# A four-layer transformer kernel: a new table of steps, and maximum's scores and key scores always in one interleaved round

## The diff under test

`pe_scores_apart` goes, and every half step with a `now` or a `then` is one interleaved round. The tables of steps are new: some side jobs lie one to four half steps earlier or later, for batch 0 up to three earlier, and for batches 4 to 7 the end is laid out anew. The preparation of the ternary weight on VectorE is cut into four parts and laid into half steps -10 to -7; the conversion of batch 0's mask goes from GpSimd to VectorE and ahead of the norm's application. The dummy matmuls that keep TensorE busy are fewer at the start (28 and 24 for 64, 8 for 10 per step), and 48 new ones come before the last batch's transposes for the router. A first exponential on ScalarE loads its table early, and the waits for a bank of PSUM that another job had are also kept where a job moves to one of the scores' banks.

```diff
--- before.py
+++ after.py
@@ -72,7 +72,7 @@
 BEFORE_PROBS = [0 if n < 4 else CHUNK_NO[ORDER[n - 4].kind, ORDER[n - 4].b, ORDER[n - 4].c] + 1 for n in range(len(ORDER))]
 
 
-CONTEXT_AT = {8 * b + (1 if b == 7 else 3): b for b in range(1, NB)}
+CONTEXT_AT = {8 * b + (2 if b == 7 else 3): b for b in range(1, NB)}
 
 
 def values_place(kind, b, c):
@@ -84,15 +84,17 @@
 
 
 
-PE_SLOT = {"wb": -6, "wa": 2, "T_A": -32, "T_B": 4, "wo": 36, "had": 5, "wv": 22, "T_F": 39, "T_q": 7, "tern": 8, "f1_0": 40,
-           "wk": 10, "f1_1": 43, "T_R": 59, "lg": 60, "f1_2": 44, "T_C": 13, "f1_3": 45, "wq": 14,
-           "f2_0": 48, "f2_1": 48, "f2_2": 50, "f2_3": 51, "f2_4": 51, "f2_5": 51, "f2_6": 53, "f2_7": 54}
-VE_SLOT = {"wb": -28, "stA": -34, "apA": -33, "x1": 2, "apB": 3, "y": 36, "apF": 37, "quant": 5, "qcap": 6, "yf": 54,
-           "apG": 55, "yq": 8, "stR": 57, "apR": 58, "stC": 10, "apC": 11, "lgc": 60}
-AC_SLOT = {"wb": -6, "qA": -32, "vC": 22, "hbT": 4, "zT": 39, "qT": 7, "kC": 10, "xrT": 59, "g0": 43, "xcT": 13, "g1": 45,
+PE_SLOT = {"wb": -5, "wa": 0, "T_A": -32, "wv": 18, "wo": 35, "T_B": 3, "had": 4, "T_F": 39, "T_q": 6, "tern": 8, "f1_0": 40,
+           "T_R": 58, "f1_1": 42, "lg": 59, "f1_2": 43, "wk": 12, "T_C": 13, "f1_3": 45, "wq": 14,
+           "f2_0": 46, "f2_1": 50, "f2_2": 52, "f2_3": 53, "f2_4": 53, "f2_5": 53, "f2_6": 54, "f2_7": 54}
+VE_SLOT = {"wb0": -10, "wb1": -9, "wb2": -8, "wb3": -7, "stA": -35, "mask": -32, "apA": -34, "x1": 0, "apB": 2, "y": 35,
+           "quant": 4, "qcap": 5, "apF": 37, "yf": 54, "apG": 55, "yq": 8, "stR": 56, "apR": 57, "stC": 10, "apC": 11,
+           "lgc": 59}
+AC_SLOT = {"wb": -5, "qA": -32, "vC": 18, "hbT": 3, "zT": 39, "qT": 6, "xrT": 58, "g0": 42, "kC": 12, "xcT": 13, "g1": 45,
            "qC": 14}
-PO_SLOT = {"rsA": -34, "xb": -33, "rsB": 2, "rsF": 36, "yb": 37, "rsG": 54, "aff": 55, "x2": 8, "rsR": 57, "rsC": 10,
+PO_SLOT = {"rsA": -35, "xb": -34, "rsB": 0, "rsF": 35, "yb": 37, "rsG": 54, "aff": 55, "x2": 8, "rsR": 56, "rsC": 10,
            "xe": 12, "mk": -21}
+ONCE = ("wb", "wb0", "wb1", "wb2", "wb3", "mask")
 MOVED = {}
 
 
@@ -101,19 +103,19 @@
         MOVED[job, b] = step
 
 
-move(0, T_q=6, qT=6, qcap=5, tern=7, yq=7, x2=7, wk=8, kC=8, stC=8, rsC=8, apC=9, T_C=10, xcT=10, wq=11, qC=11,
-     stA=-32, rsA=-32, apA=-31, xb=-31, T_A=-30, qA=-30, wv=19, vC=19)
+move(0, stA=-32, rsA=-32, apA=-31, xb=-31, T_A=-30, qA=-30, wa=2, x1=2, rsB=2, apB=2, T_q=5, qT=5, qcap=4, tern=6, yq=6,
+     x2=6, wk=7, kC=7, stC=7, rsC=7, apC=8, T_C=8, xcT=8, wq=8, qC=8, xe=9)
 move(1, stA=-9, rsA=-9, apA=-8, xb=-8, T_A=-7, qA=-7, mk=-10)
-move(4, f2_2=111, f2_3=111, f2_4=112, f2_5=112, f2_6=113, f2_7=113, f2_0=111, f2_1=111, yf=113, rsG=113, apG=114, aff=114,
-     stR=116, rsR=116, apR=117, T_R=122, xrT=122, lg=123, lgc=123)
-move(5, wo=114, y=114, rsF=114, apF=115, yb=115, T_F=116, zT=116, f1_0=117, f1_1=118, g0=118, f1_2=119, f1_3=120, g1=120,
-     f2_0=121, f2_1=121, f2_2=121, f2_3=122, f2_4=122, f2_5=122, f2_6=123, f2_7=123, yf=124, rsG=124, apG=125, aff=125,
-     stR=126, rsR=126, apR=127, T_R=128, xrT=128, lg=129, lgc=129)
-move(6, wv=113, vC=113, wo=124, y=124, rsF=124, apF=125, yb=125, T_F=126, zT=126, f1_0=127, f1_1=128, g0=128, f1_2=129,
-     f1_3=130, g1=130, f2_0=131, f2_1=131, f2_2=132, f2_3=132, f2_4=132, f2_5=133, f2_6=133, f2_7=133, yf=133, rsG=133,
-     apG=134, aff=134, stR=135, rsR=135, apR=136, T_R=139, xrT=139, lg=140, lgc=140)
-move(7, wa=112, x1=112, rsB=112, apB=113, T_B=114, hbT=114, had=115, quant=115, qcap=115, T_q=116, qT=116, tern=117, yq=117,
-     x2=117, wk=118, kC=118, stC=118, rsC=118, apC=119, T_C=120, xcT=120, wq=121, qC=121, xe=121, wv=124, vC=124, wo=134,
+move(4, f2_0=111, f2_1=111, f2_2=112, f2_3=112, f2_4=112, f2_5=113, f2_6=113, f2_7=113, yf=114, rsG=114, apG=115, aff=115,
+     stR=117, rsR=117, apR=118, T_R=121, xrT=121, lg=122, lgc=122)
+move(5, wo=114, y=114, rsF=114, apF=115, yb=115, T_F=117, zT=117, f1_0=118, f1_1=120, g0=120, f1_2=121, f1_3=122, g1=122,
+     f2_0=124, f2_1=124, f2_2=125, f2_3=125, f2_4=126, f2_5=126, f2_6=127, f2_7=127, yf=127, rsG=127, apG=128, aff=128,
+     stR=129, rsR=129, apR=130, T_R=131, xrT=131, lg=132, lgc=132)
+move(6, wv=116, vC=116, wo=124, y=124, rsF=124, apF=125, yb=125, T_F=128, zT=128, f1_0=129, f1_1=130, g0=130, f1_2=131,
+     f1_3=132, g1=132, f2_0=133, f2_1=133, f2_2=133, f2_3=133, f2_4=134, f2_5=134, f2_6=134, f2_7=134, yf=135, rsG=135,
+     apG=136, aff=136, stR=137, rsR=137, apR=138, T_R=139, xrT=139, lg=140, lgc=140)
+move(7, wa=112, x1=112, rsB=112, apB=112, T_B=113, hbT=113, had=114, quant=114, qcap=114, T_q=115, qT=115, tern=116, yq=116,
+     x2=116, stC=117, rsC=117, apC=117, T_C=118, xcT=118, wq=119, qC=119, xe=118, wk=120, kC=120, wv=124, vC=124, wo=134,
      y=134, rsF=134, apF=135, yb=135, T_F=136, zT=136, f1_0=137, f1_1=137, f1_2=137, f1_3=137, g0=137, g1=137, f2_0=138,
      f2_1=138, f2_4=139, f2_5=139, f2_2=140, f2_3=140, f2_6=141, f2_7=141, yf=141, rsG=141, apG=142, aff=142, stR=143,
      rsR=143, apR=144, T_R=145, xrT=145, lg=146, lgc=146)
@@ -124,7 +126,7 @@
 
 
 def due(slots, step):
-    return [(job, b) for job in slots for b in (BATCHES if job != "wb" else [0]) if step_of(slots, job, b) == step]
+    return [(job, b) for job in slots for b in (BATCHES if job not in ONCE else [0]) if step_of(slots, job, b) == step]
 
 
 def ahead(slots, job, other, b):
@@ -142,7 +144,7 @@
            "T_F": ("m1", "z_T_copied", 1, 1), "f1_0": ("m1", "gelu_done", 4, 1), "f1_2": ("m1", "gelu_done", 4, 3),
            "f2_0": ("m1", "yf_ready", 1, 1), "wa": ("v", "x1_ready", 1, 1), "wo": ("v", "y_ready", 1, 1),
            "f1_1": ("v", "gelu_done", 4, 2), "f1_3": ("v", "gelu_done", 4, 4)}
-OTHER_BANK = {("T_F", 7): "k0", ("f1_0", 7): "k1", ("f1_2", 7): "r0", ("f1_3", 7): "r1"}
+OTHER_BANK = {("f1_3", 6): "r1", ("T_F", 7): "k0", ("f1_0", 7): "k1", ("f1_2", 7): "r0", ("f1_3", 7): "r1"}
 
 
 def bank_name(job, b):
@@ -155,9 +157,9 @@
 
     names = list(PE_SLOT)
     found = {}
-    for bank in ("m0", "m1", "v"):
+    for bank in ("m0", "m1", "v", "r0", "r1", "k0", "k1"):
         jobs = [(step_of(PE_SLOT, job, b), names.index(job), job, b) for job in PE_BANK
-                for b in (BATCHES if job != "wb" else [0]) if bank_name(job, b) == bank]
+                for b in (BATCHES if job not in ONCE else [0]) if bank_name(job, b) == bank]
         if bank == "m1":
             jobs += [(step_of(PE_SLOT, "wb", 0), names.index("wb"), "wb", 0)]
         if bank == "v":
@@ -208,6 +210,7 @@
         ident = sb("ident", [P, P])
         ident_b = sb("ident_b", [P, P], BF16)
         half_neg = sb("half_neg", [P, QT])
+        first_exp = sb("first_exp", [P, QT])
         st6 = {k: sb(f"st6_{k}", [P, QT, 6]) for k in "ABCFGR"}
         mv = {k: sb(f"mv_{k}", [P, QT, 2]) for k in "ABCFGR"}
         var_eps = {k: sb(f"var_eps_{k}", [P, QT]) for k in "ABCFGR"}
@@ -384,7 +387,7 @@
                 eng.wait_ge(max_taken, 2 * len(ORDER))
             elif bank_name(job, b) in ("k0", "k1"):
                 eng.wait_ge(bias_added, 2 * len(C_ORDER))
-            elif (job, b) in TURN:
+            if (job, b) in TURN:
                 name, count = TURN[job, b]
                 eng.wait_ge(norm_done if name == "norm_done" else S[name], count)
 
@@ -476,25 +479,6 @@
                 ins_then.then_inc(max_scores, 1)
             if now is not None:
                 ins_now.then_inc(scores_ready, 1)
-
-        def pe_scores_apart(pe, now, then, half):
-            pe_wait_maximum(pe, then, half)
-            if then.kind == A:
-                for n in range(2):
-                    pe_mask(row_scores[:, n, :], then, 0)
-            for t in range(QT):
-                for j in heads_of(group(then, half)):
-                    ins_then = pe_maximum_scores(then, j, t)
-            ins_then.then_inc(max_scores, 1)
-            pe_wait_scores(pe, now, half)
-            if now.kind == A:
-                for n in range(2):
-                    pe_mask(key_scores[:, n, :], now, 1)
-            pe.wait_ge(max_added, half_number(now, half) + 1)
-            for t in range(QT):
-                for j in heads_of(group(now, half)):
-                    ins_now = pe_scores(now, j, t)
-            ins_now.then_inc(scores_ready, 1)
 
         def pe_maximum_rows(pe, q, half):
             n = half_number(q, half)
@@ -595,6 +579,9 @@
             if job[:3] == "f2_":
                 pe_f2(pe, b, *divmod(int(job[-1]), 4), job == "f2_7")
             if job == "T_R":
+                if b == NB - 1:
+                    pe.wait_ge(max_added, 2 * len(ORDER))
+                    pe_keep_busy(48, ps_r)
                 pe.wait_ge(ln_done["R"], b + 1)
                 pe_transposes(ps_m[0], nrm["R"], ident, S["xr_T"])
             if job == "lg":
@@ -608,19 +595,17 @@
         def ps_m0_bf16(i):
             return ps_m[0][:, 0:256].bitcast(BF16)[:, i * P:(i + 1) * P]
 
-        def pe_keep_busy(count):
```

(62 more changed lines are left out.)

## What the kernel has to compute

```python
# x, ctx: 8 x 256 x 256, float32; bias: 8 x 16 x 256 x 256; mask: 8 x 1 x 256 x 256
x = x + _L0_xattn_ref(_layernorm(x), ctx, ctx, mask, W, b)              # 16 heads of 16, masked, softmax, projection
x = x + _L0_ffn_ref(_layernorm(x), weight)                              # Hadamard, 4-bit quantised x, ternary weight
x = x + _L1_xattn_ref(_layernorm(x), ctx, bias, Wq, Wk, Wv, Wo, W1, b1, W2, b2, g1, be1, g2, be2)
x = x + _L1_ffn_ref(_layernorm(x), Wr, W1, b1, W2, b2)                  # 8 experts, each takes its 512 best of 2048 tokens
...
def _L0_xattn_ref(q, k, v, padding_mask, W, b):
    scores = einsum('bhqd,bhkd->bhqk', split(q), split(k)) / sqrt(16)
    scores = where(padding_mask == 0, -1e9, scores)
    return merge(softmax(scores) @ split(v)) @ W.T + b
...
def _L1_xattn_ref(x_q, x_kv, bias, ...):
    scores = einsum('bhqd,bhkd->bhqk', split(x_q @ Wq.T), split(x_kv @ Wk.T)) / sqrt(16) + bias
    x = x_q + merge(softmax(scores) @ split(x_kv @ Wv.T)) @ Wo.T
    h = gelu(layer_norm(x, g1, be1) @ W1.T + b1)                        # 256 -> 1024
    return layer_norm(x + h @ W2.T + b2, g2, be2)                       # 1024 -> 256
```

## Where the time went without the edit

| | |
|---|---|
| median of 3 runs | 1023.83 us |
| the profiled execution | 1025.06 us, its span 1023.0 us |
| PE busy | 860.6 us, 84% |
| DVE busy | 671.0 us, 66% |
| ACT, POOL busy | 388.8 us, 461.5 us |
| chain that ended last | PE 53%, DVE 28%, issue 8%, ACT 5% |

### Profiler output for the unedited kernel

The page is one execution under the profiler, slowest core; times in us unless marked ns, Lnnn a source line. Parts: engine busy times, 40 slices in busy tenths (PEclk is TensorE's granted clock), DMA queues, the critical chain, the costliest instruction groups (busy, mean ns, idle before and its releaser), DMA issues.

```text
span 1023.0 us, 18009 instructions
## 1 busy us (share of the span) xinstructions
PE 860.6 (84%) x7149; PEld 622.7 (61%) x7149; DVE 671.0 (66%) x1500; ACT 388.8 (38%) x595; POOL 461.5 (45%) x404
## 2 busy tenths in 40 slices
PE   4999977878998998999899978977723299999995
PEld 3556644455565565565565656755522289999985
DVE  3455478787798699699599477473247566666441
ACT  0222133325424524523523514432210066666662
POOL 4433435445346436436435333151221247777752
PEclk8999899999999999999999988979665589999998
DMA  5501443424434434434424334340032025555541
GB/s 187 200 24 45 191 164 130 156 98 151 154 120 149 144 115 149 139 118 146 150 80 149 131 113 174 115 145 1 21 112 73 21 64 140 148 135 133 134 74 21
DMA packets 47696, 120.57 MB, mean 118 GB/s; under 512 B 4736, under 2 KB 33920, under 8 KB 39424
## 3 DMA queue, kind: packets, MB, share of 16 engines
q1 hardware_dynamic: 41472, 111.06, 31.8%
q0 software_dynamic: 6144, 8.39, 4.6%
HBM read 111.05 MB, written 8.39 MB: 117 GB/s over the span
## 4 chain that ended last, share of the span: by engine, by line
PE 53%; DVE 28%; issue 8%; ACT 5%; POOL 2%; DMA 2%; SPq 1%; POOLq 0%; DVEq 0%; ACTq 0%
PE row_scores L434 8%; PE ps_v L522 6%; PE row_scores L1276 5%; PE ps_m L540 4%; DVE probs L675 4%; PE ps_v L1293 3%; PE ps_r L1293 3%; DVE row_scores L652 3%; DVE row_max L645 3%; PE key_scores L450 3%; PE ps_v L404 2%; PE key_scores L454 2%; DVE attnT_C L684 2%; PE ps_r L504 2%; DVE attnT_A L684 2%
## 5 line engine op out<-in xcount | busy, mean ns | idle before, releaser
L959 POOL TENSOR_TENSOR probs<-probs 128x512 f32<-128x512 f32 x128 | 162.6, 1272 | 127.0 <-ACT probs L829 65.1
L829 ACT ACTIVATE probs<-probs 128x1024 f32<-128x1024 f32 x64 | 67.6, 1057 | 257.4 <-DVE probs L675 257.3
L652 DVE CUSTOM_DVE_ANT_0 row_scores<-row_scores,bias_q 128x256 f32<-128x256 f32 x256 | 100.8, 456 | 69.6 <-PE row_scores L434 69.5
L826 ACT ACTIVATE probs<-key_scores 128x1024 f32<-128x1024 f32 x64 | 65.5, 1024 | 154.6 <-PE key_scores L450 154.6
L645 DVE TENSOR_REDUCE row_max<-row_scores 128x4 f32<-128x1024 f32 x64 | 78.1, 1221 | 44.1 <-PE row_scores L434 44.0
L675 DVE TENSOR_TENSOR probs<-key_scores,bias_k 128x1024 f32<-128x1024 f32 x64 | 77.9, 1217 | 8.1 <-PE key_scores L450 8.1
L434 PE MATMUL row_scores<-k_op_a,q_op_A 32*128 32x256 f32 x512 | 74.4, 408 | 10.3 <-DVE q_op_C L661 10.3
L434 PE MATMUL row_scores<-k_op_c,q_op_C 32*128 32x256 f32 x512 | 77.2, 421 | 5.6 <-DVE row_max L652 4.3
L450 PE MATMUL key_scores<-q_op_C,k_op_c 32*128 32x256 f32 x512 | 76.0, 416 | 0.6 <-DVE q_op_C L661 0.5
L450 PE MATMUL key_scores<-q_op_A,k_op_a 32*128 32x256 f32 x512 | 75.2, 412 | 1.1 <-DVE q_op_A L661 1.1
L1358 POOL TENSOR_TENSOR w_l<-w1e,w_h 128x512 fp32r<-128x512 f32 x32 | 52.3, 1664 | 42.0 <-ACT w_h L1309 42.0
(11 more groups left out here) (239 smaller groups left out, 2183.5 us busy)
## 6 DMA issues: line engine op xcount, KB each, us to landing
bias_q<-in_bias_q SPq DMA_DIRECT2D x32, 1024.0 KB, 4.9
bias_k<-in_bias_k SPq DMA_DIRECT2D x32, 1024.0 KB, 5.0
w1e<-in_w1e SPq DMA_DIRECT2D x8, 1024.0 KB, 5.2
w2e<-in_w2e SPq DMA_DIRECT2D x8, 1024.0 KB, 6.6
k_op_a<-in_k_a SPq DMA_DIRECT2D x32, 128.0 KB, 2.3
mask_int<-in_mask SPq DMA_DIRECT2D x8, 512.0 KB, 5.7
v_op_A<-in_v_a SPq DMA_DIRECT2D x8, 512.0 KB, 5.3
w<-in_w SPq DMA_DIRECT2D x2, 1024.0 KB, 9.2
```

What stands on the lines that cost most here:

```text
L652: ins = nc.vector.tensor_tensor_reduce(row_scores[:, j, qt * SEQ:(qt + 1) * SEQ], row_scores[:, j, qt * SEQ:(qt + 1) * SEQ], bias_q[:, m % ...
L826: nc.scalar.activation(of, key_scores[:, :, :], ACT.Exp).then_inc(exp_done, 1)
L829: nc.scalar.activation(of, of, ACT.Exp).then_inc(exp_done, 1)
L959: nc.gpsimd.tensor_tensor(both[:, :, 0, :], both[:, :, 0, :], both[:, :, 1, :], ALU.add).then_inc(blocks_summed, 1)
```

## Timing with the edit

Run time went down by 4.3%.

The kernel after takes 980.66 us (median, 978.52 to 983.16) against 1024.7 us for the kernel before (its three runs and a fourth): ratio 0.9571, 95% interval 0.9544 to 0.9598, 44 us faster. The span of the profiled execution fell from 1023.0 to 976.7 us.

The account below looks back on a forecast made before the run. The prediction took TensorE as the limit at the start and VectorE in places in C alone. Gains of 12 + 3 + 4 + 2 = 21 us, with none from the middle, gave 1004 us, range 990 to 1018 us.

Parts of the forecast that it names:

- the middle stretch: Where A and C alternate: no gain counted; a shifted job can cost a microsecond per batch.
- the end: C alone: 0; tail: 2 us from the last output projection before half the previous batch's second feed-forward layer.
- the mask's conversion: At the start, on VectorE instead of GpSimd, the first round should come 3 to 4 us earlier: 3 us.
- batch 0's chain: Serial layers from 78.83 to 119.53 us: links up to three steps earlier and shorter dummy matmuls gain 4 us.
- Whole rounds in A alone: 14 half steps of A limited by TensorE: 1.06 us less each, some 0.4 us given back in light ones: 12 us.
- Whole rounds in C alone: 12 half steps: waiting for the bias addition costs up to 1.1 us in some, saves as much elsewhere: 0.
- The rival named in the prediction: Batch 0's chain keeps its end at 119 us, C alone loses 12 x 1.1 us, the middle a little: 1035 us.

## Afterwards

### Why the prediction was wrong

The prediction was 1004 us, with a range of 990 to 1018 us; the kernel took 980.66 us. The direction was right, and so was the term for the rounds. Three steps failed. Two of them were given no or almost no gain: the middle stretch, where the first attention (A) and the second (C) alternate, put at nothing or a small loss and worth 15 us, and the end (the half steps of C alone and the tail behind them), put at 2 us and worth 15 to 18 us. The third was put too high: the mask's conversion and batch 0's chain (its layers from A's output projection to the first round of the middle), 7 us in the sum, were worth about 1 us where the middle begins.

**The main cause.** The gain is mostly the new table of steps, in the middle and at the end. With the middle of the table alone put into the old kernel it became 1.7% faster (ratio 0.983, 0.9769 to 0.9892; its span 15.0 us shorter). With the old end put back, the new kernel took 996.41 us, 15 us more than the 981.46 us that the new kernel took on the same chip with one set of scores behind the other in C alone, a change that by itself made no difference; its span was 13.0 us longer than that of the new kernel. Whole rounds alone, that is the maximum's scores and the key scores interleaved in every half step, made the old kernel 1.3% faster (ratio 0.9866, 0.9823 to 0.9909; span 12.8 us shorter). The three add up to 41 us by the spans of single executions, which shortened by 46 us in all, and to 46 us by the timed runs, which shortened by 44. They are not quite independent: with the new table the rounds in A alone are worth 7.3 us by timed runs.

**Whole rounds in A alone: right.** The prediction said that 14 half steps, limited by TensorE, lose 1.06 us each and give back about 0.4 us of it in the light ones, 12 us. Put alone into the old kernel whole rounds made A alone 12.1 us shorter and the span 12.8 us. A light half step fell from 4.03 to 3.43 us: the interleaved round of 16 matmuls takes as long as 8 did, and VectorE's maximum of 1.24 us, hidden before behind the key scores, is now on the path. The Trainium skill, in TensorE: Matmul & The Clock Gate (Part 3: Packing small matmuls — row/col tiling), says that matmuls of a 32-row tile each run at the same time when they stand in different row groups; this case's trace agrees, with 1.09 us for a set of 8 in two row groups and 1.07 us for two sets in four.

**Whole rounds in C alone: right.** The prediction said 0, loss and gain cancelling. With the two sets of scores apart there alone the new kernel took 981.46 us against 980.66, and under the old table that stretch stayed at 124 us with whole rounds. That the sum is about 0 is shown; a loss and a gain of 1.1 us in single half steps were not looked at one by one.

**The mask and batch 0's chain: right up to the end of that chain, wrong in what it was worth.** The prediction had 3 us for the mask's conversion, moved from GpSimd (3.65 us, from 15.10 us) to VectorE (0.66 us, at 8.54 us), and 4 us for batch 0's chain. The first round does start 4.3 us earlier (14.62 for 18.90 us), and the clock is at 2.4 GHz until about 70 us, where before it stood at 1.2 GHz from about 18 to 28 us; the stretch from A's output projection to the end of C's query projection fell from 39.0 to 32.4 us. But at half step 26, a dozen further, where the alternation of A and C has settled, the new kernel is 14.4 us ahead, and the old one with whole rounds and nothing else 13.6 us; the new one without whole rounds is not ahead at all (173.0 us, as before). So 0 to 0.8 us is left of a term of 7. It went in the first rounds behind the gap, of which the first starts 20.6 us earlier than before and the fifth only 14.7 us: the row maximum stood behind a normalisation and norm A's statistics on VectorE, TensorE stood for 2.8 us of 5, the granted clock fell to 1.2 GHz for about 10 us, a round took 2.03 us, and a projection of 2.36 us stands there in the new table. The new kernel has no dummy matmuls in that place (it ends them with half step 8 and not 16). All four traces with the fewer dummies have the clock at 1.2 GHz for 7 to 17 us between 100 and 125 us; of the seven with the old ones only the kernel before has it, for 7 us. No run changed the dummies alone, so their part is not shown.

**The middle: wrong.** The prediction gave the stretch in which A and C alternate no gain, and said only that a shifted job can cost a microsecond per batch there; a reason for the nothing it did not give. The 16 half steps of a batch take 78.1 us before and 75.0 us after, 15 us over the stretch. TensorE was busy for 269 of the 300 us from 200 us on before, and for 282 after, so there was idle time to win. The waits of TensorE tell where the rest was, and could have been read from the trace of before: 7.8 us from 200 to 500 us for the quantisation on VectorE, and 4.6 us for the exponentials behind the GELU on ScalarE. The Trainium skill, in Perfetto Trace Analysis (Optimization Strategy), says to look on the engine in question for the gaps and for what releases them; this case's waits are such gaps. In this kernel they paid only when the engine that releases them had room. In the old table VectorE had norm F's application and the quantisation in one half step, and its row maximum, for which the next round waits, behind both. Timeline of VectorE in the kernel before, with the quantisation of batch 4 and norm F of batch 2, and the wait on TensorE (start us, us):

```profile
373.32 2.03 DVE L701 TENSOR_SCALAR nrm_AF<-y_attn,mv_F,rstd_F 128x256 f32<-128x256 f32 x2
375.27 0.68 DVE L734 TENSOR_REDUCE q_amax<-ps_m 128x2 f32<-128x512 f32 x1
...
376.95 0.88 DVE L744 TENSOR_SCALAR q_rnd<-ps_m,q_inv 128x256 f32<-128x256 f32 x2
377.75 1.22 DVE L645 TENSOR_REDUCE row_max<-row_scores 128x4 f32<-128x1024 f32 x1
...
377.89 2.00 PE L404 MATMUL ps_m<-w_v,ctxT_c 128*128 128x256 f32 x8 [1.74 <-DVE q_rnd L744]
```

The new table puts the quantisation one half step ahead and fills TensorE with three parts of the feed-forward's second layer while it runs. In the kernel after, the same batch:

```profile
351.20 0.88 DVE L735 TENSOR_SCALAR q_rnd<-ps_m,q_inv 128x256 f32<-128x256 f32 x2
351.62 2.76 PE L524 MATMUL ps_m<-w,hidT 128*128 128x256 f32 x12
```

Half steps 5 and 6 of a batch's 16 take 8.6 us for 11.4. The new table also gets the router's logits ahead of the key projection, and the copy of the keys out of the way of the GELU; half steps 10 to 12 take 15.7 us for 16.1.

None of the moves that were tried alone does it. In the old kernel, with the value projection alone moved as in the new table, the 16 half steps of a batch took 80.2 us, with the key projection alone 85.1 us, with the whole chain of the first layers 78.9 us, with the whole feed-forward and router group 78.6 us, and with both groups 74.5 us. Each half of the table empties one half step and fills another which only the other half empties: the chain brings the output projection into a half step that still holds two parts of the second layer, and the other group brings three parts to the Hadamard product. My own first reading, that the value projection's wait of 1.74 us was there to be taken, fell with its run: the wait is VectorE's, the next round has it if the projection does not, and the projection's 1.73 us had been free where they stood.

**The end: wrong in size.** The prediction gave 0 for the table in C alone and 2 us for the tail; they brought 10.1 and 7.6 us. With the old end in the new kernel 9.7 of the 10.1 and 4.8 of the 7.6 us are gone; what brings the other 2.8 us of the tail is not separated. Of the tail the traces show two parts. Before, VectorE did the addition of the previous batch's feed-forward and its statistics (712.03 to 713.80 us) ahead of the last normalisation, for which the last output projection waited; from the end of the last values to the end of that projection passed 10.6 us, now 5.4 us (709.21 to 719.81 us before, 671.87 to 677.26 us after). The step that the prediction named, that projection ahead of half of the previous batch's second feed-forward layer, is there, and its 2 us were too little. And that projection ran at the lower clock, 3.77 us for 8 matmuls against 1.74 us now. The mean granted clock of the tail is 0.74 before and 0.87 after.

The 48 new dummy matmuls end at about 701 us, and nothing shows a gain from them: the clock is at 1.2 GHz from 703 us on, and the transposes for the router behind them take 1.13 us, as before (1.10). In C alone, the mean clock is 0.88 before and 0.93 after, and the stretch with the old end in the new kernel is as long as before; which of its jobs counts there was not separated.

**The rival named in the prediction**, that batch 0's chain keeps its end and C alone loses, did not come about: the chain's last projection ended 22 us earlier, and C alone lost nothing. That the chain would gain little was right all the same, by another way: its lead went behind the gap.

### What to carry to other kernels

In a software pipeline whose order is fixed by a table, a stretch with a 90% busy engine can still hold 4% of its time (75.0 us for 78.1 here): list who waits for whom over one period, before the stretch is called full, and ask which in-order engine the wait belongs to. A job that stands behind such a wait can be free: here, taking it away moved the wait and added the job's own 1.73 us elsewhere. So the moves of a new table have to be judged together, each half step's load on each engine. A lead at one mark is not yet a gain: batch 0's chain ended 22 us earlier, and of that nearly all but the rounds' share was gone a dozen half steps later. And when dummy matmuls are trimmed, look at the granted clock in the gaps behind them.

### What the runs showed of the hardware that I had not expected

- The same start can bring the clock up 17 us apart. In the old start TensorE stands for 5.55 us ahead of the first masks, which wait for GpSimd's conversion. In the seven traces with that start the clock then stood at 1.2 GHz from 16 to 19 us on for 10 us (the kernel before, the one with whole rounds alone, the one with the feed-forward and router group), 14 us (with the key projection moved), 20 us (with the chain moved, with the whole middle) or 27 us (with the value projection moved), though their first 28 us hold nearly the same work. The last lost 7.8 us by it against the kernel before; TensorE was busy for 25.0 of its 27 us. In the four traces with the new start, whose dummies run up to the first masks, the clock was at 2.4 GHz from the first masks to 59 us at least. The new kernel's timed runs lie between 978.5 and 983.2 us, those of the kernel before between 1022.6 and 1038.2 us; that the start is the reason fits this, but was not shown.
- Norm F's application on VectorE took 2.03 us for its two instructions in the old order, 0.76 and 1.35 us, while GpSimd added blocks of probabilities (372.66 to 373.93 us) and subtracted blocks of values (373.89 to 375.20 us). In the old kernel with the chain of the first layers moved it took 0.72 us, in a stretch (380.61 to 381.33 us) in which GpSimd did nothing. The Trainium skill, in SBUF — State Buffer (SBUF: two separate sides), says that one pair of ports is shared by GpSimd and by VectorE where VectorE runs in a 2-port mode or reads two inputs from SBUF, and that whoever starts first holds it for the whole instruction while the other waits; the trace fits that, and no run here separates it.
